# Moving 74 scatters of an edge list earlier, and the spread of row numbers from GpSimd to ScalarE

**Profiler page.** The page is one execution under the profiler, slowest core; times in us unless marked ns, Lnnn a source line. Parts: engine busy times, 40 slices in busy tenths (PEclk is TensorE's granted clock), DMA queues, the critical chain, the costliest instruction groups (busy, mean ns, idle before and its releaser), DMA issues.

```text
span 12685.4 us, 200083 instructions
## 1 busy us (share of the span) xinstructions
PE 9933.5 (78%) x68289; PEld 8103.4 (64%) x68289; DVE 7953.4 (63%) x13507; ACT 3668.0 (29%) x6620; POOL 6473.2 (51%) x6676
## 2 busy tenths in 40 slices
PE   6984478858584888665689889989998998998444
PEld 5753467847573333454589779978987898544333
DVE  7776465645365888767689667766876686301334
ACT  2510220502304776432333043205311430353000
POOL 1777767777777777100035704560564156203776
PEclk9966799989897999887899999999999999998555
DMA  1000586846573333222799779978987998775222
GB/s 59 4 3 19 182 254 176 288 138 201 191 217 84 106 106 105 79 76 63 245 319 361 220 257 323 306 205 288 330 279 218 308 328 239 272 299 199 53 53 56
DMA packets 1072948, 2382.72 MB, mean 188 GB/s; under 512 B 199094, under 2 KB 385770, under 8 KB 1044908
## 3 DMA queue, kind: packets, MB, share of 16 engines
q0 software_dynamic: 354208, 926.60, 26.3%
q10 hardware_dynamic: 403392, 811.55, 18.2%
q1 hardware_dynamic: 314444, 632.21, 14.0%
HBM read 1211.28 MB, written 1158.47 MB: 187 GB/s over the span
## 4 chain that ended last, share of the span: by engine, by line
PE 39%; POOL 31%; issue 15%; DVE 7%; DMA 6%; ACT 1%; DVEq 0%; POOLq 0%; ACTq 0%; SPq 0%
PE ps L2057 16%; PE ps L2078 14%; POOL list_f L763 7%; POOL list L763 6%; POOL rows_work L784 6%; POOL rows_work L819 6%; POOL rows_work L795 6%; PE ps L2169 5%; DMA rows_work<-near 2%; DMA rows_work<-messages_R,rows_R 1%; PE ps L1989 1%; DMA rows_work<-messages_F,rows_R 1%; DMA ADM<-near 1%; DVE onehot L1385 1%; PE ps L2070 1%
## 5 line engine op out<-in xcount | busy, mean ns | idle before, releaser
L819 POOL DMA_INDIRECT rows_work<-messages_F,rows_R x1890 | 1803.7, 954 | 3584.0 <-DMA messages_F<-rows_work 2010.3
L2057 PE MATMUL ps<-H,onehot 128*128 x23760 | 3211.4, 286 | 404.2 <-DVE rows_work L1540 107.3
L2057 PEld LDWEIGHTS ps<-H,onehot 128*128 128x128 f32 x23760 | 2926.1, 196 | 602.8 <-issue 579.2
L2078 PE MATMUL ps<-rows_work,onehot 128*128 128x128 f32 (+1 forms) x15840 | 2145.3, 281 | 487.5 <-DMA rows_work<-messages_F,rows_R 289.8
L2078 PEld LDWEIGHTS ps<-rows_work,onehot 128*128 128x128 f32 x15840 | 1980.9, 193 | 618.6 <-issue 589.5
L966 ACT CAST onehot<-rows_work 128x512 f32<-128x512 uint8 x1980 | 1222.8, 618 | 3163.4 <-PE ps L2057 2110.4
L1540 DVE TENSOR_TENSOR rows_work<-ps,list_words 128x512 f32<-128x512 f32 x2160 | 1484.1, 688 | 488.7 <-PE ps L2057 488.6
L1548 DVE TENSOR_TENSOR onehot<-ps,list_words 128x512 f32<-128x512 f32 x1980 | 1354.3, 687 | 635.7 <-PE ps L2078 632.0
L784 POOL DMA_INDIRECT rows_work<-rel_table,rows_F x832 | 786.9, 946 | 967.3 <-DMA rel_table<-list_words 714.0
L1989 PE MATMUL ps<-rows_work,onehot 128*128 128x132 f32 (+1 forms) x3520 | 698.7, 361 | 722.7 <-DVE rows_work L1398 525.5
L819 POOL DMA_INDIRECT rows_work<-messages_R,rows_R x1080 | 1021.1, 945 | 389.8 <-issue 289.7
(11 more groups left out here) (350 smaller groups left out, 10892.9 us busy)
## 6 DMA issues: line engine op xcount, KB each, us to landing
messages_F<-rows_work ACTq DMA_DIRECT2D x630, 792.0 KB
messages_R<-rows_work ACTq DMA_DIRECT2D x360, 792.0 KB
rel_table<-list_words SPq DMA_DIRECT2D x196, 1024.0 KB, 3.8
rows_work<-onet SPq DMA_DIRECT2D x480, 192.0 KB
gat_rows<-rows_work SPq DMA_DIRECT2D x220, 264.0 KB, 2.1
rows_work<-gat_rows SPq DMA_DIRECT2D x220, 264.0 KB, 2.7
ADM<-onet SPq DMA_DIRECT2D x240, 192.0 KB
rows_work<-near SPq DMA_DIRECT2D x180, 192.0 KB
```

Source lines behind the costliest of these rows:

```text
L819: pool.indirect_dma_start(out=ring2[:, G2 % RING2, :], out_offset=None, in_=rows_dram[PASSES[r]], in_offset=bass.IndirectOffsetOnAxis(ap=t ...
L2057: ins = mm(ps[:, G1 % 3, j * P:(j + 1) * P], onet_f[G1 % 2][:, j * P:(j + 1) * P], hflat[:, bass.ds(of, FEAT)], start=True, stop=True)
L2078: ins = mm(into, member, ring2[:, G2 % RING2, j * AUX:j * AUX + width], start=False, stop=True, skip_group_check=True)
```

**Starting point.**

| | before |
|---|---|
| median of 3 runs | 12676.56 us (12662.78 to 12687.25) |
| the profiled execution's own time | 12687.25 us |
| its span in the profile | 12685.4 us |
| TensorE busy | 9933.5 us (78%) |
| VectorE busy | 7953.4 us (63%) |
| GpSimd busy | 6473.2 us (51%) |
| ScalarE busy | 3668.0 us (29%) |
| chain that ended last | PE 39%, POOL 31%, issue 15% |

**Computes.**

```python
def _sage_conv(h, src, dst, W_self, W_neigh, b):          # three times
    msg_sum = jax.ops.segment_sum(h[src], dst, num_segments=N_NODES)
    h_neigh = msg_sum / jnp.maximum(deg, 1.0)[:, None]
    return h @ W_self + h_neigh @ W_neigh + b
...
h = jnp.maximum(_layernorm(x, axis=-1), 0.0)
x = x + _L0_gnn_ref(h, src, dst, ...)                      # SAGE
h = jnp.maximum(_layernorm(x, axis=-1), 0.0)
x = x + _L1_gnn_ref(h, edge_index, ...)                    # attention
...
xt = (x @ W.T + bias).reshape(n, H, C)                     # in _L1_gnn_ref
alpha = leaky_relu(sum(xt * a_src)[row] + sum(xt * a_dst)[col], 0.2)
amax = jax.ops.segment_max(alpha, col, num_segments=n)
```

**Patch.**

`FILLS` now gives 420 scatters after the gathers of layer 0, 411 after those of layer 1 and none after those of layer 2. The naming of rows and the copies to `fetch_in` and `nodes_in` on VectorE stand directly behind `dense(2)`, ahead of the addition to X, the normalization and `dense(3)`. The spread of the row numbers runs on ScalarE, ahead of the square root of that normalization; that of the node numbers stays on ScalarE behind `copy_turned(3)`. GpSimd waits for the last copy of the row spread, as before, and VectorE no longer waits for it.

```diff
-FILLS = [0, 385, 757, EC]
+FILLS = [0, 420, EC, EC]
...
                 for c in range(FILLS[r], FILLS[r + 1]):
                     scatter("F", c)
-            pool.wait_ge(blocks_loaded, 16)
-            pool.wait_ge(nodes_copied, 1)
-            for b in range(BLOCKS):
-                if b % 10 == 0:
-                    begin = begins_of(mybir.EngineType.Pool, "F", b, min(10, BLOCKS - b))
-                if b:
-                    pool.wait_ge(rows_spread, b)
-                at = begin[b % 10]
-                nc.gpsimd.tensor_copy(fetch_out[:, b:b + 2 * REAL][:, bass.ds(at, REAL)], fetch_in[:, bass.ds(at, REAL)]).then_inc(rows_spread, 1)
-            pool.wait_ge(rows_spread, BLOCKS)
-            nc.gpsimd.tensor_copy(rows_of_all, fetch_out[:, 0:TILES]).then_inc(rows_spread, 1)
             table_at(pool, "peak")
             pool.wait_ge(rows_spread, BLOCKS + 1)
             peak_gathers()
...
-            def spread_nodes():
+            def spread(into, of, bias, done):
                 for b in range(BLOCKS):
                     if b % 10 == 0:
                         begin = begins_of(mybir.EngineType.Activation, "F", b, min(10, BLOCKS - b))
                     if b:
-                        act.wait_ge(nodes_spread, b)
+                        act.wait_ge(done, b)
                     at = begin[b % 10]
-                    nc.scalar.activation(nodes_out[:, b:b + 2 * REAL][:, bass.ds(at, REAL)], nodes_in[:, bass.ds(at, REAL)], ACT.Identity,
-                                         bias=node_base[:, b:b + 1]).then_inc(nodes_spread, 1)
+                    if bias is None:
+                        nc.scalar.copy(into[:, b:b + 2 * REAL][:, bass.ds(at, REAL)], of[:, bass.ds(at, REAL)]).then_inc(done, 1)
+                    else:
+                        nc.scalar.activation(into[:, b:b + 2 * REAL][:, bass.ds(at, REAL)], of[:, bass.ds(at, REAL)], ACT.Identity,
+                                             bias=bias[:, b:b + 1]).then_inc(done, 1)
...
                 copy_turned(k)
+            act.wait_ge(blocks_loaded, 16)
+            act.wait_ge(nodes_copied, 1)
+            spread(fetch_out, fetch_in, None, rows_spread)
+            act.wait_ge(rows_spread, BLOCKS)
+            nc.scalar.copy(rows_of_all, fetch_out[:, 0:TILES]).then_inc(rows_spread, 1)
             root_of(1)
             copy_turned(3)
-            act.wait_ge(blocks_loaded, 16)
-            act.wait_ge(nodes_copied, 1)
-            spread_nodes()
+            spread(nodes_out, nodes_in, node_base, nodes_spread)
...
                 dense(k)
-            st(v.tensor_tensor(X[:, :, :], X[:, :, :], H[:, :, :], ALU.add))
-
-
-            st(norm_relu(1))
-            dense(3)
             dve.wait_ge(list_loaded, 16)
             st(v.tensor_copy(rows_of_list["F"][:, :], lists["F"][:, :, 1]))
...
             v.tensor_copy(nodes_in[:, 0:REAL], lists["F"][:, 0:REAL, 2]).then_inc(nodes_copied, 1)
+            st(v.tensor_tensor(X[:, :, :], X[:, :, :], H[:, :, :], ALU.add))
+
+
+            st(norm_relu(1))
+            dense(3)
...
             dve.wait_ge(nodes_spread, BLOCKS)
-            dve.wait_ge(rows_spread, BLOCKS + 1)
             v.tensor_copy(lists["F"][:, :, 2], nodes_out[:, 0:TILES]).then_inc(rows_named, 1)
```

**After the run.** Slower: a run takes 0.61% more time than it did.

The changed kernel is slower: 12745.75 us median of 6 runs (12734.73 to 12774.55) against 12681.9 us of the kernel before, timed beside it. These two medians lie 64 us apart. The ratio is taken over all 17 runs of the changed kernel, whose mean is 12756.9 us: it is 1.0061, with an interval of 1.0049 to 1.0073, which is +77 us (+62 to +93) on 12681.9 us.

What follows compares the result with a forecast made beforehand. GpSimd was taken to set the pace, its scatters already holding up the gathers of layers 1 and 2. Sum: 12676.6 + 93.5 for 74 scatters - 3 for the tail = 12767 us, range 12748 to 12788.

Steps and rivals of the forecast that it cites:

- The price of the scatters: Ahead of the gathers of layers 1 and 2: 35 and 39 more scatters cost 74 x 1.263 = 93.5 us.
- The strongest rival: Gathers of layers 1 and 2 held by something other than scatters, 74 more hidden: about 12674 us; chance 0.02 faster.
- The tail: From the end of dense(2) into the peak pass: the new order gives back only 3 us.
- the row spread: On ScalarE after naming and copies: about 62 us, 49 steps at 1.14 us plus offset loads and last copy.
- the node spread: On ScalarE, from 95 to 156 us behind dense(2), releasing VectorE at 158.
- the ring of four quads: At the peak pass: gathers start at 135 us, only four quads (20 us) fit; effective start about 145 against 148.5.
- the wait for the root: In the normalization behind dense(2): square root wanted at 39 us, falls at 67, a hold-up of 28 us.
- the attention products: Behind dense(3), which ends at 97 us: products done at 124, their table written at about 135, when peak gathers start.
- the forecast release of VectorE: Before the peak pass: VectorE is free 158 us behind dense(2), after the node spread ends at 156.

**Why the prediction was right.**

It forecast slower, 12767 us, in a range of 12748 to 12788. The ratio puts the time 77 us (62 to 93) above the kernel before, and the forecast was 90 us above it. On the 12676.6 us that the forecast started from, the ratio gives 12754 us, inside the range; the median of the six runs timed with the kernel before, 12745.75 us, lies 2 us below it.

**Main cause, shown.** The kernel lost 77 us because GpSimd now issues 74 scatters, some 93 us of work, ahead of gathers that TensorE is already waiting for. Two indirect DMA streams share GpSimd's program order: 831 scatters of a list that isn't wanted until the attention layer, and the gathers that TensorE waits for in every SAGE layer. Before the change the scatters already ran on after the messages of layers 1 and 2 were made, so that TensorE stood still for 128.5 and 117.4 us. The change moved 74 scatters from behind the last gathers, where they ran under dense and normalization work, to in front of the gathers, and the waits grew to 177.2 and 168.1 us. With the scatter counts alone changed the kernel was slower by a ratio of 1.0068 (1.0048 to 1.0087); with everything else changed and the 74 scatters left out it took 0.9992 (0.9982 to 1.0001) of the time before.

**The price of the scatters, right and slightly small.** The prediction took 74 times the 1.263 us from one scatter's start to the next, 93.5 us. In the profiled executions dense(2) ended 99.1 us later, counted from the first scatter. Three kernels with the 74 scatters early (the changed one, the one with only the counts changed, and the one with the row spread back on GpSimd) ended it 99.1, 101.8 and 102.3 us late; the two others that had the old counts ahead of it (the new order alone, and the one without the 74 scatters) ended it 4.3 and 9.3 us late, so that stretch varies by some 9 us without any scatter moved. The means of the three and of all with the old counts (0, 4.3 and 9.3) are 96.5 us apart.

**The strongest rival, refuted.** That something other than the scatters released the gathers would have hidden the 74 and made the kernel 3 us faster, by the forecast. With only the scatter counts changed it lost 86 us.

**The tail, the step that was mis-sized.** The prediction gave it 3 us of gain; it gave 10.1, from the end of dense(2) to the last peak gather (1282.2 us before, 1272.1 after). The chain of steps was the one described: the row spread holds up the square root, the node spread then releases VectorE, and the ring of four quads limits the early gathers. But the row spread was put at 62 us, by the spacing of the node spread, 1.14 us a copy. A plain copy without a bias came every 1.02 us, and from the end of the naming to the last copy it took 55.5 us. So the wait for the root was 21.8 us instead of 28, the attention products, their table and with it the gathers came some 7 us sooner than forecast, and the gathers began 127 us behind dense(2) instead of 135. The node spread, put at 61 us, took 58.2, as it had before the change; it began at 86.7 instead of 95, and VectorE was free at 145 instead of 158.

**Luck in the 3 us and in the sum.** The forecast let the gathers wait about 10 us in the ring, with an effective start of 145 us and 20 us of gathers before it, so that they go on at 165 us, 7 us behind the forecast release of VectorE. They did wait 10.65 us, but went on 13 us behind its release. With VectorE free only at 158 us the same 13 us would have made the tail a loss of 2 to 3 us, as an estimate (158 + 13 - 20 against 148.5): the error in the spreads and this one pulled against each other. The two terms also missed in ways that cancel: the scatters cost 5.6 us more than forecast, the tail gave back 7.1 us more, and in the profiled executions the last peak gather came 89.0 us late, against the 90 of the forecast.

**What the new order is worth.** Moving the row spread to ScalarE costs 21.5 us, from the end of dense(2) to the last peak gather, against leaving it on GpSimd, since the root waits behind it; the times of the two kernels, +77 and +67 us, have intervals that overlap. With only the scatter counts changed the stretch was already 9.5 us shorter, by the wait for the list, so that the new order as a whole added 0.6 us of gain; with the row spread left on GpSimd the gain was 31.6 us. Naming early pays only when the list is early: with the scatters left at their old places and the new order kept, VectorE waited 50.8 us for the list with the normalization still to do, and the kernel was slower by 1.0034 (1.0019 to 1.0050). The two halves of the change do not add: the scatter counts alone cost 86 us, the new order alone 43, both together 77, because the early scatters remove the wait that the new order made.

**An expectation that missed.** For the new order alone 74 us of waiting had been expected, as the list landed 74 us behind dense(2) in the kernel before. It was 50.8. The 74 us had contained four scatters of 6.4 to 7.2 us, each stretched by an operation of VectorE that the new order moved behind the wait.

**Left open.** Behind the peak pass the changed kernel was 7.4 us quicker in its profiled execution than the kernel before, though the work there is the same. The four kernels with other parts of the change were within 4 us of the kernel before in that stretch, slower all, so this is put down to variation between executions; its cause stays open, as does that of the 4 to 9 us by which the end of dense(2) varied.

**What to carry to other kernels.**

Before work moves to an earlier place in an engine's program, find out what the next instruction of that engine releases: the slack is that of the consumer, here TensorE's wait, and not the idle share of the engine. Here two DMA streams in one engine's order competed like two computations; work of low urgency belongs behind the last urgent transfer, up to the point where its own consumer would wait. And size a wait again when its neighbours move: part of a duration can be contention with them.

**What the runs showed of the hardware.**

**VectorE's operations with two inputs in SBUF stretched scatters and copies of GpSimd.** Timeline of the kernel before, GpSimd and then VectorE (start us, us):

```profile
3873.25 6.77 POOL L763 DMA_INDIRECT list_f<-list_words,rows_F  x1 [0.30 <-issue]
3880.32 0.95 POOL L763 DMA_INDIRECT list_f<-list_words,rows_F  x1 [0.30 <-issue]
...
3886.63 7.24 POOL L763 DMA_INDIRECT list_f<-list_words,rows_F  x1 [0.31 <-issue]
3894.18 6.42 POOL L763 DMA_INDIRECT list_f<-list_words,rows_F  x1 [0.30 <-issue]
3900.90 0.96 POOL L763 DMA_INDIRECT list_f<-list_words,rows_F  x1 [0.30 <-issue]
...
3872.49 6.69 DVE L1626 TENSOR_TENSOR X<-X,H 128x6272 f32<-128x6272 f32 x1
3879.22 6.69 DVE L1362 TENSOR_REDUCE stat<-X 128x49 f32<-128x6272 f32 x1
...
3886.35 6.69 DVE L1364 TENSOR_TENSOR H<-X,stat 128x6272 f32<-128x6272 f32 x1
3893.08 6.69 DVE L1365 TENSOR_TENSOR rows_work<-H 128x6272 f32<-128x6272 f32 x1
3899.80 6.69 DVE L1366 TENSOR_REDUCE stat<-rows_work 128x49 f32<-128x6272 f32 x1
```

A scatter that began inside one of these TENSOR_TENSOR ended just after it; beside a TENSOR_REDUCE of the same 6.69 us every scatter kept its 0.96 us. The copies of the row spread behaved alike: with the spread on GpSimd and the naming early, six of the 49 took 5.8 to 7.3 us instead of 0.88, each inside a two-input operation. Two of them, and VectorE's operations of that kernel:

```profile
3966.77 7.32 POOL L838 COPY rows_work<-rows_work  x1 [0.19 <-POOL rows_work L838]
3974.28 7.09 POOL L838 COPY rows_work<-rows_work  x1 [0.19 <-POOL rows_work L838]
...
3966.66 6.69 DVE L1367 TENSOR_TENSOR H<-X,stat 128x6272 f32<-128x6272 f32 x1
3973.38 7.25 DVE L1368 TENSOR_TENSOR rows_work<-H 128x6272 f32<-128x6272 f32 x1
```

The Trainium skill, "SBUF — State Buffer", section "Who interferes with whom", states that a DVE instruction with two SBUF inputs contends with a GpSimd instruction that reads SBUF; the rows above agree, for copies (5.8 to 7.3 us instead of 0.88) and for scatters, whose rows and offsets lie in SBUF (6.4 to 7.2 us instead of 0.96).

**The start of an execution varied by some 30 us.** The first scatter of the kernel came at 274.5 us before and at 253.2 after; in the four experiments at 245.7, 275.9, 256.8 and 247.6, with the same program up to there. The chain of waits, before and then after:

```profile
227.95 3.66 PE ps L1891 x16
234.10 1.60 PE ps L1859 x8
236.56 2.20 PE ps L1891 x16
241.63 1.95 PE ps L1891 x16
...
274.53 1.14 POOL list L763
```

```profile
176.31 3.66 PE ps L1885 x16
182.46 1.60 PE ps L1853 x8
184.91 2.04 PE ps L1885 x16
...
196.21 1.95 PE ps L1885 x16
...
253.21 1.14 POOL list L763
```

In both, such a piece of 16 matmuls had taken 3.66 us up to there and took 1.95 us afterwards (2.5 at most); the switch came 52 us apart. With only the scatter counts changed the pieces were short from 167.7 us on and the first scatter came at 245.7; with the new order alone they were short only from 193.5 to 218 us and took 3.66 us again from 223.8 us on, and it came at 275.9. The granted clock in the profile doesn't tell the two apart: from 184 to 236 us it reads 1.00 before, where the pieces took 3.66 us, and 0.97 after, where they took 1.95. What brought the switch stays open. It goes with 21 us between two executions, a third of the 60.1 us by which the two profiled spans differ, and in favour of the slower kernel, and so a comparison of two single executions would have misjudged this change.
